# VectorE's order of work in the rounds of a graph-attention layer: weighing and adding placed before the scores

**Profile.** One profiled execution on the slowest core, in us unless ns is written; L12 is line 12 of the kernel. 1 busy time (PEld: TensorE's weight loads), 2 busy tenths in 40 slices (PEclk: granted clock), 3 DMA queues, 4 the chain that ended last, 5 costly groups with the idle time before them and its releaser, 6 DMA issues. The chain is left out here.

```text
span 3711.5 us, 60713 instructions
## 1 busy us (share of the span) xinstructions
PE 2308.8 (62%) x17813; PEld 2019.6 (54%) x17814; DVE 2138.3 (58%) x5167; ACT 312.5 (8%) x738; POOL 1653.9 (45%) x1674
## 2 busy tenths in 40 slices
PE   3499999949999441845771524645279325555554
PEld 2399999939999431734661413534224225454442
DVE  5588888884333640845787023645685335556666
ACT  0111111110000110000000100000003111001001
POOL 0177777700000027777720577777000577564410
PEclk9699999965555655555555556757689556566567
DMA  1366666603222142745630435545105545454430
GB/s 30 100 192 186 185 185 186 185 23 91 76 76 59 46 114 64 192 121 137 169 120 4 114 81 136 159 115 143 33 3 221 197 131 176 124 168 124 123 121 21
DMA packets 268484, 439.14 MB, mean 118 GB/s; under 512 B 50325, under 2 KB 156547, under 8 KB 264611
## 3 DMA queue, kind: packets, MB, share of 16 engines
q1 hardware_dynamic: 201762, 271.75, 23.1%
q0 software_dynamic: 66560, 165.39, 17.8%
HBM read 329.19 MB, written 107.76 MB: 118 GB/s over the span
## 5 line engine op out<-in xcount | busy, mean ns | idle before, releaser
L985 POOL DMA_INDIRECT rows<-gat_table,idx_src x832 | 814.3, 979 | 515.8 <-POOLq L1666 262.9
L695 POOL DMA_INDIRECT rows<-rel_src_table,idx x416 | 435.8, 1048 | 297.6 <-DVE idx L1303 152.7
L935 DVE TENSOR_TENSOR acc<-acc,psum 128x136 f32 (+1 forms) x1248 | 370.0, 296 | 170.3 <-DVE acc L935 53.3
L913 PE MATMUL psum<-rows,wide_a 128*128 128x136 f32 x1664 | 361.4, 383 | 50.9 <-issue 25.6
L1131 POOL DMA_INDIRECT x_nodes<-typed_table,idx_typed x212 | 201.3, 949 | 393.0 <-DMA h_t_spill<-h_t 310.9
L913 PEld LDWEIGHTS psum<-rows,wide_a 128*128 128x128 f32 x1664 | 313.6, 273 | 62.8 <-issue 35.5
L913 PE MATMUL psum<-values,wide_a 128*128 128x144 f32 x832 | 203.0, 410 | 195.2 <-issue 128.5
L671 PE MATMUL psum<-weighted,onehot 128*128 128x128 f32 x832 | 322.1, 491 | 0.2 <-issue 0.2
L913 PEld LDWEIGHTS psum<-values,wide_a 128*128 128x128 f32 x832 | 170.2, 279 | 219.8 <-issue 216.1
L1086 PE MATMUL psum<-dst_parts,onehot_t 128*128 x2496 | 256.2, 178 | 50.1 <-DVE onehot_t L707 21.3
L808 PE MATMUL psum<-ident,h_nodes 128*104 128x128 f32 (+3 forms) x80 | 20.4, 424 | 416.1 <-DVE h_nodes L1062 396.7
(11 more groups left out here) (380 smaller groups left out, 4290.2 us busy)
## 6 DMA issues: line engine op xcount, KB each, us to landing
wide_a<-hot_rows SPq DMA_DIRECT2D x208, 256.0 KB
stash<-values SPq DMA_DIRECT2D x104, 256.0 KB
values<-stash SPq DMA_DIRECT2D x104, 256.0 KB, 2.6
hot_rows<-wide_a SPq DMA_DIRECT2D x104, 256.0 KB
onehot_t<-hot_t_rows SPq DMA_DIRECT2D x208, 128.0 KB, 3.0
typed_table<-ring SPq DMA_DIRECT2D x25, 1024.0 KB, 3.9
edge_row<-dst_rows SPq DMA_DIRECT2D x106, 128.0 KB
edge_row<-relation_rows SPq DMA_DIRECT2D x106, 128.0 KB
```

Source lines behind the costliest of these rows:

```text
L695: nc.gpsimd.indirect_dma_start(out=rows[:, g, u, :], out_offset=None, in_=table[:, :], in_offset=bass.IndirectOffsetOnAxis(ap=idx[:, g * G ...
L913: last = nc.tensor.matmul(f.stages[n % len(f.stages)][:, (u % 2) * f.width:(u % 2 + 1) * f.width], f.onehot[:, q % HOT_RING, u, :], f.valu ...
L935: nc.vector.tensor_tensor(c.acc[:, windows[u], :], c.acc[:, windows[u], :], f.stages[n % len(f.stages)][:, (u % 2) * f.width:(u % 2 + 1) * ...
L985: nc.gpsimd.indirect_dma_start(out=rows[:, q % GAT_RING, u, 0:GAT_ROW], out_offset=None, in_=table[:, :], in_offset=bass.IndirectOffsetOnA ...
```

**Starting point.**

| | before |
|---|---|
| median of three runs | 3712.93 us (3712.61 to 3714.41) |
| the profiled execution, its time and its span | 3713.3 us, 3711.5 us |
| VectorE busy over the whole span | 2138.3 us (58%) |
| TensorE matmuls busy | 2308.8 us (62%) |
| GpSimd busy | 1653.9 us (45%) |
| granted TensorE clock, mean | 0.677 |
| products of the HGT layer, first and last start | 2913.0 and 3582.0 us |
| VectorE busy in 3100 to 3150 us | 28.16 of 50 us |
| TensorE matmuls busy in the same stretch | 30.18 of 50 us |
| GpSimd busy in the same stretch | 38.10 of 50 us |
| GpSimd busy in 3200 to 3250 us | 16.94 of 50 us |

**Task.**

```python
k = _decomp(node_feat, node_type, w_comp_k, w_basis_k).reshape(n, H, DK)   # H = 8, DK = 16
q = _decomp(node_feat, node_type, w_comp_q, w_basis_q).reshape(n, H, DK)
v = _decomp(node_feat, node_type, w_comp_v, w_basis_v).reshape(n, H, DK)
kt = jnp.einsum('nhi,thij->tnhj', k, relation_att)[edge_type, src]
e = (q[dst] * kt).sum(-1) * relation_pri[edge_type] * scale
m = jax.ops.segment_max(e, dst, num_segments=n)
ex = jnp.exp(e - m[dst])
denom = jax.ops.segment_sum(ex, dst, num_segments=n)
a = ex / denom[dst]
vt = jnp.einsum('nhi,thij->tnhj', v, relation_msg)[edge_type, src]
agg = jax.ops.segment_sum(a[..., None] * vt, dst, num_segments=n)
```

**Modification.**

`order` takes a second argument, `late`, that moves the marks of the groups ahead by that share of a group. Only VectorE's sequence in the HGT layer uses it, with 0.6; TensorE, SyncE and the other layers keep the sequence of before. With 26 groups of both kinds VectorE went: score 0, weigh 0, score 1, weigh 1, add 0, score 2, and so on; now it goes: weigh 0, score 0, weigh 1, add 0, score 1, weigh 2, add 1, score 2. Where the counts of the two chunks differ the marks interleave otherwise. No instruction is added, and none is taken away.

```diff
-def order(k):
+def order(k, late=0.0):
 
     ahead = chunk_groups(k) if k < N_CHUNKS else (0, 0)
     behind = chunk_groups(k - 1) if k else (0, 0)
-    marks = [((i + 0.5) / ahead[1], 0, ahead[0] + i) for i in range(ahead[1])]
+    marks = [((i + 0.5 + late) / ahead[1], 0, ahead[0] + i) for i in range(ahead[1])]
     marks += [((i + 0.5) / behind[1], 1, behind[0] + i) for i in range(behind[1])]
     return [(kind, q) for _at, kind, q in sorted(marks)]
...
             for k in range(N_CHUNKS + 1):
                 behind = None
-                for kind, q in order(k):
+                for kind, q in order(k, 0.6):
                     if kind == 0:
                         dve.wait_ge(gathered[q % LANDING], 16 * GROUP * (q // LANDING + 1))
                         dve.wait_ge(f.fetched, q + 1)
```

**Predicted.** The prediction took a closed loop of VectorE and TensorE to bound the HGT layer's middle chunks, with gathers as the next floor. Gains of 25 and 49 us made 74: 3713 - 74 = 3639 us, given as 3640, range 3612 to 3682.

**Effect.** Run time went down by 2.7%.

The kernel took 3612.22 us (median of four runs, 3610.32 to 3613.86) against 3713.67 us before: a ratio of 0.9726, 95% interval 0.9709 to 0.9743. That is 101 us less, where 74 were forecast; the time lies at the lower end of the range. In the experiments one of 13 executions of the kernel before (3549.78 us, granted clock 0.715) and one of the four of the last experiment's kernel (3449.74 us, 0.738) were some 165 us shorter at a higher granted clock; the others of each kernel lie within 5 us of one another, and the medians given (3714.27 and 3615.33 us) lie among them.

A forecast was written before the change was run, and what follows sets the result against it.

The forecast's parts named there:

- The mechanism: HGT layer's middle chunks: weigh, sum, fetch, score form a closed loop; weighing a step ahead opens it; waits total 142.2 us.
- The count of rounds: Second to fifth chunks: nearly all rounds of second and fifth, two thirds of third and fourth open, some 64 of 78.
- The second chunk: HGT layer's chunk of 26 groups: gathers set a floor of 5.04 us a group, so it gains about 25 us.
- the size of an open round in the other three chunks: Third to fifth chunks: 38 loosened rounds gain 1.3 us each, 49 us in all.
- The cut: Third to fifth chunks: the wait of about 1.87 us a round, less a part for TensorE's own length, gives 1.3 us.
- The way to a slower kernel: HGT layer: later scores free query banks later, holding up adds by 0.5 us in 78 rounds: 3752 us; chance 0.03.

The follow-up runs named there:

- the last experiment's kernel: The changed kernel with four more matmuls in each fetch, the first of the three parts being multiplied twice: 3615.33 us.

**Why the time fell, and why by more than forecast.**

**The mechanism was right.** The prediction said that weighing, sum, fetch and score followed one another in a closed loop, and that a weighing one step ahead of the score opens it: then a fetch stands behind an older sum, and the score finds it done. Products waited 142.2 us for TensorE's fetches before and 28.2 us after, and the HGT layer's four chunks in which scores and sums interleave became 102.9 us shorter. That the order of VectorE relative to TensorE's is the cause was shown from both sides: with TensorE's sequence shifted by the same amount the wait was 145.9 us and the time 3717.11 us, as before; with VectorE's sequence left alone and TensorE's fetches moved earlier the time was 3638.95 us, with the gain in the three chunks where the sequences differ and nothing in the second.

**The count of rounds was right.** Of 78 rounds 64 were said to open; the trace has 14 closed rounds where the two sequences put them, 8 in the third chunk and 6 in the fourth, with waits of 16.3 and 11.2 us. With a larger shift, by which none is closed, the wait was 0.7 us and the time 3598.95 us.

**The second chunk was sized well.** It was to gain about 25 us, limited by gathers at some 5.0 us a group; it gained 28.8. After the change its last group was copied out at 3169.78 us and multiplied at 3169.79.

**The step that failed is the size of an open round in the other three chunks.** The prediction took 1.87 us of mean wait, cut it to 1.3 us for TensorE's own length, and so got 49 us for 38 rounds; they gave 74 us, 1.95 us each. The cut had no row behind it: by the prediction's own rows TensorE's pair of sum and fetch (about 3.6 us) was no longer than VectorE's round without its wait (3.63 us). An open round measured 3.54 us and was VectorE's work: its products did not wait for TensorE, and TensorE was idle for 0.70 us of the round, until VectorE had weighed. The missing 25 us are nearly all the cut (38 x 0.57 = 22 us); the other 3 us match VectorE's round, which was 3.54 us and not 3.63 (38 x 0.09 = 3 us). A run with four more matmuls in each fetch, 3615.33 us, doesn't test this: in open rounds it left TensorE's busy time as it was (16.80 us over six rounds, 16.82 in the changed kernel). So what a longer TensorE part would cost stays open.

**The prediction also left out the clock, which weighed little in its sum.** It sized TensorE's pair from closed rounds, in which the sum took 2.26 us. Over the whole third chunk's rounds the granted clock was 0.62 before and 0.81 after; in the open rounds it was 1.00 (2.4 GHz), and the sum took 1.38 us. In the closed rounds TensorE was idle for about 2.2 us ahead of every sum, in the open ones for 0.70 us. The Trainium skill says, in "TensorE: Matmul & The Clock Gate", Part 1, that the half rate is the default and that activity releases it; the rows agree, with 0.62 and 1.00. Even at the old lengths the pair, added up without the overlap of its two parts, 2.26 + 1.49 = 3.75 us, would have exceeded VectorE's round by only 0.21 us, at most 8 us over 38 rounds (an estimate from these rows).

**The way to a slower kernel did not come about.** Fetches held up by later scores were to lengthen each of the 78 rounds by 0.5 us; in the third chunk the adds waited 3.8 us for TensorE's sums after the change and 1.9 us before.

After the layer's last softmax the kernel was 1.8 us slower than before (109.1 us from there to the end instead of 107.3), and the first chunk ended 0.5 us later; both are small beside the rest, and neither was tested.

**What to carry to other kernels.**

Where two engines hand work back and forth, write down both sequences and ask for each wait what stands just ahead of it in the other engine's sequence: if it is work that needs what the waiting engine issued last, the round is a closed loop, and its length is that of the chain of parts that wait on one another (here score, weighing, sum and fetch, 5.74 us), more than either engine's own work. Shifting one sequence by a step, on either engine, brought it down to the busier engine's work (here 3.54 us) without an instruction more; with unequal counts, count the rounds that fall back into step. Size the open round by the busier engine's own work and take nothing off without a row, and don't take the other engine's durations from the closed loop, in which it may run at a lower clock (here 0.62 against 1.00).

**What the runs showed of the hardware.**

TensorE's clock followed the handing over: 0.62 in closed rounds and 1.00 a few microseconds earlier, in open rounds of the same chunk with the same matmuls. The eight matmuls of a sum took up to 2.26 us in the former and 1.38 us in the latter. At the granted clock of 1.00 a fetch of 16 matmuls took no longer than one of 12 (1.66 and 1.63 us; TensorE busy 16.80 and 16.82 us over six rounds). The gathers kept a pace of about 5.0 us a group in the second chunk though the share of DMA time rose, from 0.59 (175 GB/s) before to 0.65 (193 GB/s) after, from 3060 to 3170 us in both.
